# Four graph layers in one software pipeline: layer 3's steps spread round the whole turn

### Which function is being tuned?

```python
# layer 0, per batch: W = adj (256 x 256), bias = adj
s1, s2 = h @ adj[:, :128].T, h @ adj[:, 128:].T          # 256 nodes x 256 channels e
pre = s1[:, None, :] + s2[None, :, :] + b_lin            # 256 x 256 x 256
e = einsum('ije,e->ij', leaky_relu(pre, 0.2), a) + adj
x = x + sigmoid(softmax(e, axis=1) @ h)
# layer 1: xh = elu(h @ Wi + bi); edges sigmoid(tgt_i + src_j + be) * mask; aggregate;
#          elu([agg, xh * sum(edges)] @ Wn + bn); [.., xh] @ Wm + bm
# layer 2: A = exp(8 * tanh(h q k^T h^T / sqrt(128) / 8)) * adj; x = x + (A / rowsum(A)) @ h @ v
# layer 3, in = out = adj, five steps one after the other:
def step(h):
    m = adj @ h; av = concat([m, m])
    u3 = h @ u3_w.T + u3_b
    z = sigmoid(av @ w3_w.T + w3_b + u3)
    r = sigmoid(av @ w4_w.T + w4_b + u3)
    hv = tanh(av @ w5_w.T + w5_b + (r * h) @ u5_w.T + u5_b)
    return (1 - z) * h + z * hv
```

### What does the change do?

Layer 3's steps start at lot 118 of layer 2's own turn, 25 lots apart, and run on to lot 115 of the next turn; before, they started at lot 14 of the next turn, 22 lots apart, after a layer norm at its beginning. The layer norm of layer 3 (`LN3`) moves to lots 107 to 120 of layer 2's turn, reads `X3` and not the copy `X3_held` made by a DMA, and its transposes go to bank `R1`. The first message matmuls wait for `h3`, the gates for its transpose `h3T`. `X3` is written again only when its copy has been made. In the last pair step 0 works on both batches together, steps 1 to 4 on each separately. The stages of the other layers move by some lots, so that many of TensorE's visits fall on the lots of its visits for layer 3.

```diff
-POST = (dict(score=5, exp=6, transpose=10, copy=11, aggregate=14, tanh=16, residual=17),
-        dict(score=5, exp=6, transpose=12, copy=13, aggregate=16, tanh=18, residual=19))
-PRE = (dict(stats=38, factors=40, norm=42, transpose=46, copy=48, project=54, evacuate=57),
-       dict(stats=30, factors=32, norm=34, transpose=38, copy=40, project=42, evacuate=45))
-LN1 = dict(stats=19, factors=21, norm=22, transpose=28, copy=29)
-L1 = dict(shift=23, project=32, exp=34, elu=35, edge_terms=40, edge_copy=42, tanh=42, mask=45, halves=46, aggregate=49, agg_copy=51, receive=54, recv_exp=55, recv_elu=56, out=58, residual=60)
-LN2 = dict(stats=62, factors=63, norm=65, transpose=68, copy=70)
-L2 = dict(project=76, copy=78, scores=84, tanh=86, exp=87, mask=90, aggregate=98, residual=101)
-LN3 = dict(stats=2, factors=3, norm=5, transpose=10, copy=11)
-L3_AT, L3_PERIOD = 14, 22
-L3 = dict(message=0, copy=2, gates=4, reset=7, update=9, candidate=10, z_gate=12, tanh=13, state=15, transpose=18, back=20)
+POST = (dict(score=5, exp=6, transpose=11, copy=12, aggregate=15, tanh=17, residual=18),
+        dict(score=5, exp=6, transpose=14, copy=16, aggregate=22, tanh=24, residual=25))
+PRE = (dict(stats=36, factors=38, norm=40, transpose=45, copy=47, project=56, evacuate=59),
+       dict(stats=31, factors=33, norm=35, transpose=39, copy=42, project=47, evacuate=50))
+LN1 = dict(stats=20, factors=22, norm=23, transpose=28, copy=29)
+L1 = dict(shift=24, project=32, exp=34, elu=35, edge_terms=40, edge_copy=42, tanh=42, mask=45, halves=46, aggregate=49, agg_copy=52, receive=56, recv_exp=58, recv_elu=59, out=61, residual=63)
+LN2 = dict(stats=64, factors=66, norm=68, transpose=70, copy=72)
+L2 = dict(project=78, copy=81, scores=86, tanh=89, exp=90, mask=93, aggregate=103, residual=106)
+LN3 = dict(stats=107, factors=109, norm=111, transpose=118, copy=120)
+L3_FROM, L3_PERIOD = 118, 25
+L3 = dict(message=0, copy=3, gates=5, reset=9, update=11, candidate=13, z_gate=15, tanh=16, state=19, transpose=21, back=23)
...
+def layer3_lot(s, stage):
+
+    return (L3_FROM + s * L3_PERIOD + L3[stage]) % LOTS
...
-        def layer3_parts(turn, s):
...
-            if turn.m <= PAIRS:
...
+        def layer3_at(turn, t):
+
+
+            pair = turn.m - 1 if t >= L3_FROM else turn.m - 2
+            step, p = divmod((t - L3_FROM) % LOTS, L3_PERIOD)
+            return pair, step, (p if 0 <= pair < PAIRS and step < STEPS else None)
+
+        def layer3_parts(pair, s):
...
+            if pair < PAIRS - 1 or s == 0:
+                return [(slice(0, 2 * N), slice(0, 2 * NB), R0, R1, STEPS * pair + s + 1, (STEPS - 1) * pair + s)]
...
@@ VectorE
+                    need(dve, x3_held, turn.at(16, -16))
                     for n in range(4):
...
-                if t == LN3["stats"]:
-                    dve.wait_ge(x3_held, turn.at(16, -16))
-                stats(t, LN3, 2, X3_held, pair)
...
+                if turn.has_l12:
+                    if t == LN3["stats"]:
+                        dve.wait_ge(x3_ready, turn.at(1, 0))
+                    stats(t, LN3, 2, X3, turn.at(1, 0))
...
+                        dve.wait_ge(x3_held, 16 * (pair + 1))
                         dve.tensor_tensor(OUT[:, blocks_], rows(gates[:, cols_]), X3_held[:, blocks_], ALU.add).then_inc(out_ready, 1)
...
@@ ScalarE
-                norm(t, LN3, 2, X3_held, h3, pair)
-                if t == LN3["copy"]:
-                    act.wait_ge(hT_psum[2], pair)
-                    act.activation(h3T[:], R0[:], ACT.Copy).then_inc(hT_ready[2], 1)
...
+                    norm(t, LN3, 2, X3, h3, turn.at(1, 0))
+                    if t == LN3["copy"]:
+                        act.wait_ge(hT_psum[2], turn.at(1, 0))
+                        act.activation(h3T[:], R1[:], ACT.Copy).then_inc(hT_ready[2], 1)
...
@@ TensorE
-                if t == LN3["transpose"]:
-                    pe.wait_ge(h_ready[2], pair)
-                    turn_blocks(2, R0)
...
+                if t == LN3["transpose"] and turn.has_l12:
+                    pe.wait_ge(h_ready[2], turn.at(1, 0))
+
+                    need(pe, out_ready, turn.at(1, -1))
+                    turn_blocks(2, R1)
...
-                            pe.wait_ge(hT_ready[2], pair)
+                            pe.wait_ge(h_ready[2], pair + 1)
...
                         pe.wait_ge(mT_ready, step)
+                        if s == 0:
+                            pe.wait_ge(hT_ready[2], pair + 1)
```

More of the change, by code:

```diff
@@ L141, in stage_costs @@
     for s in range(STEPS):
-        put(vector, L3, L3_AT + s * L3_PERIOD, update=6, state=18)
-        put(scalar, L3, L3_AT + s * L3_PERIOD, copy=4.8, reset=5.7, z_gate=5.7, tanh=5.7, back=4.8 if s < STEPS - 1 else 0)
+        for stage, cost in dict(update=6, state=18).items():
+            vector[layer3_lot(s, stage)] += cost
+        for stage, cost in dict(copy=4.8, reset=5.7, z_gate=5.7, tanh=5.7, back=4.8 if s < STEPS - 1 else 0).items():
+            scalar[layer3_lot(s, stage)] += cost
     return vector, scalar, pool
@@ L198, in spare_blocks @@
     for s in range(STEPS):
-        spare[L3_AT + s * L3_PERIOD + L3["state"]] += 2
+        spare[layer3_lot(s, "state")] += 2
     return spare
@@ L435, in gnn_stack @@
         out_ready, out_stored = sem("out_ready"), sem("out_stored")
-        def layer3_parts(turn, s):
-            if turn.m <= PAIRS:
-                return [(slice(0, 2 * N), slice(0, 2 * NB), R0, R1, turn.at(STEPS, s + 1 - 2 * STEPS),
-                         turn.at(STEPS - 1, s - 2 * (STEPS - 1)))]
+        def layer3_at(turn, t):
[5 more added lines that the diff above has]
+                return [(slice(0, 2 * N), slice(0, 2 * NB), R0, R1, STEPS * pair + s + 1, (STEPS - 1) * pair + s)]
             return [(slice(y * N, (y + 1) * N), slice(y * NB, (y + 1) * NB), (R0, S[0])[y], (R1, S[1])[y],
-                     STEPS * (PAIRS - 1) + 2 * s + y + 1, (STEPS - 1) * (PAIRS - 1) + 2 * s + y - 1) for y in range(2)]
+                     STEPS * pair + 2 * s + y, (STEPS - 1) * pair + (2 * s - 2 + y if s > 1 else 1)) for y in range(2)]
         def rows(ap):
@@ L529, in norm @@
             def norm(n, turn):
-                factors(var[:, n], minus_mean[:, n], rstd[:, n], shift[:, n], 4, ln_eps[n], ln_rstd[n], ln_shift[n], turn.at(1, -(n // 2)))
+                factors(var[:, n], minus_mean[:, n], rstd[:, n], shift[:, n], 4, ln_eps[n], ln_rstd[n], ln_shift[n], turn.at(1, 0))
             def blocks(turn, t):
@@ L587, in body @@
                         pre(turn.at(2, y + 2))
-                    for n, (ln, runs) in enumerate(((LN1, turn.has_l12), (LN2, turn.has_l12), (LN3, turn.has_l3))):
-                        if t == ln["factors"] and runs:
+                    for n, ln in enumerate((LN1, LN2, LN3)):
+                        if t == ln["factors"] and turn.has_l12:
                             norm(n, turn)
@@ L811, in layer3 @@
             def layer3(t, turn):
-                pair = turn.at(1, -1)
-                if t == LN3["stats"]:
-                    dve.wait_ge(x3_held, turn.at(16, -16))
-                stats(t, LN3, 2, X3_held, pair)
-                s, p = divmod(t - L3_AT, L3_PERIOD)
-                if not 0 <= s < STEPS:
+                if turn.has_l12:
+                    if t == LN3["stats"]:
+                        dve.wait_ge(x3_ready, turn.at(1, 0))
+                    stats(t, LN3, 2, X3, turn.at(1, 0))
+                pair, s, p = layer3_at(turn, t)
+                if p is None:
                     return
-                for cols_, blocks_, _, gates, step, _ in layer3_parts(turn, s):
+                for cols_, blocks_, _, gates, step, _ in layer3_parts(pair, s):
                     if p == L3["update"]:
@@ L866, in body @@
                         layer2(t, turn)
-                    if turn.has_l3:
-                        layer3(t, turn)
+                    layer3(t, turn)
                     finish_lot()
@@ L988, in layer3 @@
             def layer3(t, turn):
-                pair = turn.at(1, -1)
-                norm(t, LN3, 2, X3_held, h3, pair)
-                if t == LN3["copy"]:
-                    act.wait_ge(hT_psum[2], pair)
-                    act.activation(h3T[:], R0[:], ACT.Copy).then_inc(hT_ready[2], 1)
-                s, p = divmod(t - L3_AT, L3_PERIOD)
-                if not 0 <= s < STEPS:
+                if turn.has_l12:
+                    norm(t, LN3, 2, X3, h3, turn.at(1, 0))
+                    if t == LN3["copy"]:
+                        act.wait_ge(hT_psum[2], turn.at(1, 0))
+                        act.activation(h3T[:], R1[:], ACT.Copy).then_inc(hT_ready[2], 1)
+                pair, s, p = layer3_at(turn, t)
+                if p is None:
                     return
-                for cols_, blocks_, messages, gates, step, _ in layer3_parts(turn, s):
+                for cols_, blocks_, messages, gates, step, _ in layer3_parts(pair, s):
                     if p == L3["copy"]:
@@ L1209, in layer3 @@
```

(16 more changed lines are left out.)

### What did one profiled run look like?

One profiled execution on the slowest core, in us unless ns is written; L12 is line 12 of the kernel. 1 busy time (PEld: TensorE's weight loads), 2 busy tenths in 40 slices (PEclk: granted clock), 3 DMA queues, 4 the chain that ended last, 5 costly groups with the idle time before them and its releaser, 6 DMA issues.

```text
span 5682.3 us, 116214 instructions
## 1 busy us (share of the span) xinstructions
PE 5459.8 (96%) x38800; PEld 2086.5 (37%) x38800; DVE 5131.3 (90%) x10295; ACT 5104.9 (90%) x13337; POOL 4900.6 (86%) x9638
## 2 busy tenths in 40 slices
PE   8999999999999999999999999999999999999996
PEld 2233333333333333343333333333333333333334
DVE  8999988999989999899998899998999988999893
ACT  8999989999999999898998999999989989999983
POOL 8998888889888898888898888988988888889880
PEclk9999999999999999999999999999999999999998
DMA  0000000000000000000000000000000000000000
GB/s 14 5 3 6 7 6 3 7 6 7 7 6 3 6 7 7 6 3 7 6 7 7 2 7 6 7 7 6 3 6 7 7 6 3 7 6 7 7 5 6
DMA packets 44236, 33.99 MB, mean 6 GB/s; under 512 B 4736, under 2 KB 39552, under 8 KB 43648
## 3 DMA queue, kind: packets, MB, share of 16 engines
q1 hardware_dynamic: 43648, 26.56, 1.5%
HBM read 9.77 MB, written 8.39 MB: 3 GB/s over the span
## 4 chain that ended last, share of the span: by engine, by line
PE 44%; DVE 41%; POOL 11%; issue 3%; ACT 2%; DMA 0%; SPq 0%; POOLq 0%; DVEq 0%
PE S L1097 25%; DVE ring L689 20%; PE R L1041 8%; POOL ring L560 7%; DVE ring L680 7%; DVE ring L684 5%; PE S L1041 3%; PE W L1041 3%; POOL signed L551 3%; PE R L1236 2%; PE V L1041 2%; DVE st L740 1%; DVE h3T L835 1%; DVE diff L827 1%; DVE gated L831 1%
## 5 line engine op out<-in xcount | busy, mean ns | idle before, releaser
L890 ACT ACTIVATE ring<-V,U_minus 128x256 f32<-128x256 f32 x10496 | 4067.5, 658 | 6.9 <-issue 4.5
L1097 PE MATMUL S<-ring,a_window 128*32 128x512 f32 x30720 | 3535.5, 598 | 172.1 <-DVE ring L680 82.9
L560 POOL TENSOR_SCALAR ring<-W,U 128x256 f32<-128x256 f32 x7072 | 3437.2, 500 | 71.0 <-PE S L1097 71.0
L689 DVE TENSOR_TENSOR ring<-U,W 128x1024 f32<-128x1024 f32 (+2 forms) x2688 | 2584.6, 992 | 5.5 <-ACT V L914 5.5
L1097 PEld LDWEIGHTS S<-ring,a_window 128*32 128x32 f32 x30720 | 883.8, 109 | 2514.4 <-issue 2047.7
L551 POOL TENSOR_SCALAR signed<-W_signed,U_ceiling,U_floor 128x256 f32<-128x256 f32 x2048 | 1197.7, 586 | 106.3 <-DVE ring L680 106.3
L684 DVE TENSOR_TENSOR ring<-U,W 128x256 f32<-128x256 f32 x2528 | 989.7, 407 | 0.0
L680 DVE SCALAR_TENSOR_TENSOR ring<-W,U,signed 128x256 f32<-128x256 f32 x2048 | 830.8, 469 | 8.3 <-POOL signed L551 8.3
L522 POOL TENSOR_TENSOR rstd<-var,minus_half 128x4 f32<-128x4 f32 (+1 forms) x160 | 154.3, 964 | 423.6 <-DVE var L751 372.9
L1041 PE MATMUL R<-mT,W 128*128 128x512 f32 (+1 forms) x640 | 329.7, 597 | 2.1 <-ACT mT L1000 2.1
L1041 PE MATMUL R<-AT,h 128*128 128x256 f32 x1260 | 304.7, 385 | 2.7 <-ACT h L1012 2.1
(11 more groups left out here) (188 smaller groups left out, 4425.2 us busy)
## 6 DMA issues: line engine op xcount, KB each, us to landing
X<-in_x SPq DMA_DIRECT2D x64, 128.0 KB, 2.1
X_held<-X SPq DMA_DIRECT2D x32, 256.0 KB, 2.4
out<-OUT SPq DMA_DIRECT2D x64, 128.0 KB, 2.0
logit<-in_L_gnn_w_w SPq DMA_DIRECT2D x3, 128.0 KB, 2.2
A<-in_adj SPq DMA_DIRECT2D x1, 256.0 KB, 2.8
Wn<-in_L_gnn_Wn SPq DMA_DIRECT2D x1, 128.0 KB, 2.6
Wm<-in_L_gnn_Wm SPq DMA_DIRECT2D x1, 128.0 KB, 2.4
weight<-in_L_gnn_u_w SPq DMA_DIRECT2D x2, 64.0 KB, 2.3
```

Of the source, the lines that this page charges most:

```text
L560: last = gp.tensor_scalar(ring[:, place, g, half * N:(half + 1) * N], W[:, y, c], LARGEST, U[:, y, c, i:i + 1], ALU.min, ALU.max)
L689: piece = dve.tensor_tensor(ring[:, place, g:g + groups].rearrange("p g (h j) -> p g h j", h=NB), u.unsqueeze(3).to_broadcast([P, groups, ...
L890: last = act.activation(ring[:, place, g, half * N:(half + 1) * N], W_scalar[y][:, c * N:(c + 1) * N], ACT.Relu, bias=U_minus[:, y, c, i:i ...
L1097: last = pe.matmul(S[y][g * ROWS:(g + 1) * ROWS, :], a_window[:, c, ROWS - 1 - row:2 * ROWS - 1 - row], ring[:, place, g], start=False, st ...
```

### How long did it take before?

| | before |
|---|---|
| time, median of 3 runs | 5688.49 us (5688.03 to 5688.89) |
| profiled execution: time | 5684.1 us |
| profiled execution: span | 5682.3 us |
| TensorE busy | 5459.8 us (96%) |
| VectorE busy | 5131.3 us (90%) |
| ScalarE busy | 5104.9 us (90%) |
| GpSimd busy | 4900.6 us (86%) |
| ring matmuls (L1097), instructions | 30720 |
| ring matmuls, idle time of TensorE before them | 172.1 us |
| granted TensorE clock, mean | 0.992 of full |

### What was predicted before the run?

The prediction took TensorE to bound the steady turns. From 5688 us it took 70 us for the boundary waits and 12 us for the end, giving about 5605 us, 8 in 10 between 5550 and 5680 us.

### Faster or slower?

The edit saved 1.7% of the run time.

| | before | after |
|---|---|---|
| time, median | 5688.69 us (5688.03 to 5690.47, 4 runs) | 5593.15 us (5589.92 to 5596.54, 4 runs) |
| ratio, 95% interval | | 0.9834 (0.9820 to 0.9848) |
| profiled execution: span | 5682.3 us | 5594.8 us |
| TensorE busy | 5459.8 us | 5433.9 us |
| VectorE busy | 5131.3 us | 5082.7 us |

The change made the kernel 95 us faster. In the two traces the span differs by 87.5 us: 75.0 us up to the last ring matmul (the turns with layer 0), 12.5 us behind it.

The account below looks back on a forecast made before the run.

Parts of the forecast that it names:

- TensorE bounds the steady turns: In the steady turns TensorE, busy 96% of the span, sets the pace; only its waiting and the end can shrink.
- The wait at the boundary: Between turns TensorE idles 2.07 us behind VectorE's late blocks; with the clock dip 3.0 us, at most 94 us, 70 back.
- the term for the clock: Behind the boundary's wait the clock dips, so layer 0's first matmul takes 2.08 us where its twin takes 1.12.
- Some of the wait will reappear elsewhere: Of the at most 94 us at the boundaries, three quarters, 70 us, come back; some wait returns at other places.
- 23 per turn as they were: TensorE's visits away from the ring stay at 23 per turn, and its matmuls stay unchanged.
- The end, 10 to 12 us: Last pair: earlier LN3 gains some 18 us, unsplit step 0 loses 2 to 3, moved TensorE work about 5.
- The way to slower: U and W evacuated at lot 59, emptier ring at 62 half boundaries, 2 us each: 5790 or 5750 us; slower 0.10.

### Why was the prediction right in size, and which of its steps missed?

**The main cause.** TensorE contracts blocks that the other engines put into a ring, in lots of 8, and leaves the ring 23 times a turn for visits to the other stages. The kernel became 95 us faster chiefly because TensorE waits less for the ring's blocks: 4.99 us of listed waits a turn before, 2.91 us after. Shorter gaps in its ring stretches give about 1.3 us more (an estimate from the starts of its matmuls in two turns), and one stay outside the ring less gives some 0.35 us. In all, a turn at the full clock is 4.0 us shorter. On average 1.5 us of it is given back, because TensorE's clock now falls behind a new wait in two turns of three. The turns gave 75.0 us, the end 12.5 us. That TensorE's idle stretch near the boundary between two turns was one in which the makers could not keep up is shown by a run: with some 88 us of extra TensorE work put there, in the kernel before, the time did not change (ratio 0.9998, 0.9989 to 1.0008). Which part of the new tables removed the many small waits was not taken apart. VectorE also needs 48.6 us less busy time, for 13184 blocks and not 13152, in fewer but larger instructions; whether that counted was not tried.

**"TensorE bounds the steady turns"**, judged from its 96% busy share: wrong for the stretch at the boundary, where 88 us of added work did not lengthen the kernel, so that TensorE did not set the turn's length there. The chain of work that ended last also had VectorE and GpSimd on 52% of the span before, and TensorE on 92% after. That share is not what could be gained from the makers, though: with the other stages put back on their old lots, in the kernel after, it was still 40%, while TensorE's listed waits were 0.66 us in a turn. The Trainium skill, in "Perfetto Trace Analysis", section "Identifying the Most-Contended Engine", warns that TensorE's matmul busy share is not a good measure of how close it is to its limit; the trace agrees, as an engine that was 96% busy took 88 us more of work in the same time. The next step of the prediction, that TensorE's waits could shrink and its work not, held but for one stay outside the ring less.

**The wait at the boundary, 70 us back of at most 94.** The prediction took TensorE's wait of 2.07 us at the end of each turn, and 0.96 us for the lowered clock behind it, as what could be had, and expected three quarters of it back. The size, 70 us, is near the 75.0 us that the turns gave, but it is made up differently, and that the two came so close is in part luck. The wait did go, from 2.07 us to nothing, which is 64 us in 31 turns. But the seven other listed waits, 2.92 us a turn or 90 us in 31 turns, went as well, and so did most of the shorter gaps; the prediction did not count them, and they cover the new wait described below. Its cause was half right. The thin stretch of TensorE work was it: the run with the added work ends the wait, while the run that moved ScalarE's evacuation of `U` and `W` one lot, which cut VectorE's wait for the reset gate from 2.88 to 1.34 us, left it at 2.01 us. The other half failed: the prediction had VectorE held by layer 3's output `OUT` at lot 122, and VectorE came to it without a wait; what it waited for, earlier in the turn, was the candidate of layer 3's last step, which needs TensorE's visit at lot 112. And the term for the clock (0.96 us at each boundary) was taken from one boundary. The clock fell at 15 of them; at the one at 1881 us, for instance, the same matmul took 1.12 us. Nor did a fall lengthen the turns: in the kernel before, turns average 174.39 us with it and 174.37 us without it.

**"Some of the wait will reappear elsewhere": more than some.** The prediction left a quarter of its 94 us for this. 2.91 us a turn came back some 12 lots ahead of the boundary, 90 us in 31 turns, and with it the falls of the clock. Its cause is shown. The norm of layer 3 stands at lot 111 for ScalarE, where GpSimd's `shift` is not there yet (2.58 us of waiting), and the evacuation of 3.3 us follows at lot 114, in a stretch without a visit of TensorE. With the norm two lots later the 2.51 us wait is 0.53 us, the clock no longer falls from the third turn on, and the kernel took 0.9653 of the time before and not 0.9834: 103 us less.

**Visits: "23 per turn as they were"** held, and it matters. With the other stages back on their old lots, TensorE leaves the ring 11 times more in a turn and needs 3.9 us more for the same work, 0.35 us each time. The kernel took 26 us more; it would have been some 120 us (an estimate, 3.9 us in 31 turns) had that placement not avoided the new wait and the falls of the clock. The Trainium skill, in "TensorEngine Tiling (Array Packing)", section "Tiling Modes", says that a change of the tiling mode drains TensorE; the ring matmuls use 128x32 tiles and the visits 128x128, and the 0.35 us, the price of one more stay outside the ring, agree with it.

**The end, 10 to 12 us:** close, 12.5 us, though its terms (18 us, less 2 to 3, less 5) add up to 10 or 11 us. From `X3` written to the first message matmul of the last pair it took 21.6 us before and takes 6.5 us, 15 us less (forecast 18 us); the five steps behind it take 54.7 and not 53.6 us, as one of them is no longer split (forecast 2 to 3 us), and `X3` itself comes 1.5 us later after the last ring matmul (forecast 5 us for the work moved). The rows after, from the chain of waits:

```profile
5529.62 1.14 DVE X L823 x4
...
5530.78 0.88 DVE st L754 x4
...
5536.18 1.12 PE R L1151 x4
5537.29 2.93 PE R L1056 x8
```

The statistics start 0.02 us after `X3`; before, they started at 5619.48 us, 15.2 us after `X3` and behind a DMA.

**The way to slower**, an emptier ring at both half boundaries, as `U` and `W` are evacuated two lots later: not seen. Its two times do not follow from its terms either: 62 boundaries at 2 us are 124 us, which makes 5812 us without the gain and about 5770 us with half of it, and not 5790 and 5750 us. In the trace after, at lot 64, GpSimd waits 3.58 us for the evacuation that now stands at lot 59, but TensorE has no listed wait there. The late evacuation hurt only at lot 114, together with the norm's wait.

### What carries over to other kernels?

With a ring between makers and one consumer, the busy share does not say who sets the pace: add work to the suspected engine in its idle stretch, and if the time stays, the others set it there. Spread the consumer's other work evenly over the lots, and keep it on common lots, since each visit has a price of its own. When a schedule is moved, look for one engine whose two long stages have come within a few lots of each other, above all where one of them waits for a third engine: two lots in one table were worth as much here as the whole change.

### What did the runs show of the hardware?

A wait of TensorE of 2.51 us in front of a ring lot is followed in some turns by 3.4 or 6.8 us at 1.2 of 2.4 GHz, in others by none, in the same program and with the same wait. In the kernel after, the time at the lower level runs 6.8, 3.4, 0 us turn by turn, a loss of 3.4, 1.7 and 0 us, and the turns take 173.15, 171.92 and 170.35 us, so that 2.8 and 1.6 us of the losses show in them. With the wait at 0.53 us the clock never fell in those turns. The Trainium skill, in "TensorE: Matmul & The Clock Gate", section "HAM oscillation — how this bites in real kernels", describes waits that send the clock down and make the next work start slow; the trace agrees in two turns of three. In the kernel before, where the makers set the pace near the boundary, a loss of 1.7 us to the clock cost nothing that can be seen (174.39 against 174.37 us a turn); after, where TensorE did, it cost 1.6 us.

The view of waits can leave a wait for a slow maker at "issue": 88.0 us in 62 waits had no engine's name, and moving ScalarE's norm took them away.
